# A two-layer attention and expert kernel: each row's chain moved into the next phase's loop, its queries reloaded ahead of the next keys on SyncE's queue

## The chip, the cores and the metric

The kernel runs on one core of one Trainium2 chip. The metric is the device time of one execution in microseconds, the median of several.

## The reference

x is 8 rows (batch) of 512 tokens of 256 numbers, the context 8 rows of 1024. Cut to what matters, in float32:

```python
# layer 0
q, k, v = x @ wq.T, ctx @ wk.T, ctx @ wv.T             # 16 heads of 16
att = softmax(where(mask, q k^T / 4, -inf))            # per head
x1 = x + (att v) @ wo.T                                # attention is given layer-normalized x
h = layernorm(x1)
p = softmax(h @ gate_w.T); take the top 2 of 8 experts, weights to a sum of 1
x2 = x1 + sum_e weight_e * (silu(h @ gate_e) * (h @ up_e)) @ down_e
# layer 1: the same attention with biases and another mask, then
#   64 experts, top 8, at most 128 tokens each, and a shared expert of width 512
#   that every token passes: x + shared * sigmoid(h @ shared_gate_w) + routed
```

The masks leave few context tokens active. Of the four chunks of 256 keys one is active in either layer, so every loop over chunks runs once with these inputs.

## The kernel before, in words

Both layers run through the same code, `rows(l)`, one copy on each engine, and after each a stage of the experts. `rows` is a pipeline over phases r = -3 to 7 (line 481). In phase r four rows are in work (`rows_of_phase`, line 269): row r+3 gets its queries (q), r+2 its keys and values (k), r+1 the maximum of its scores (a), row r its exp, its weighed values and then the rest of the layer (b).

A phase has two parts on every engine. `scores(l, r)` is a hardware loop over the active chunks. In it PE makes for each of the 16 heads the scores for the maximum (`scores_for_maximum`, 2 halves, line 703; in layer 0 also line 707 with the mask), the transposed scores for exp (`scores_for_exp`, lines 714 and 717), and in between the products with the values (line 730) and row r+2's keys and values (lines 742, 751). DVE reduces each half from PSUM (line 1213; three buffers), ScalarE takes the exp (line 981). GpSimd splits the keys in three bf16 parts (lines 586 to 592).

`rest(l, r)` is straight code behind the loop, the chain of row r: the transposes of the summed outputs (line 802), the normalization by DVE (line 1243), the transposes back and the output product (lines 815, 823), the sum with x (line 1252), a layer norm, whose power is GpSimd's (line 617), transposes and router logits (857, 862), the router and the dispatch by DVE (`router0`, `router1`, `dispatch`), in layer 1 the shared expert (887, ScalarE's silu at 1048, 848, 1313). It also makes row r+3's queries (830, 835, 1026, `queries_split`). The tokens are scattered by GpSimd with indirect DMAs (line 598; 8 a row in layer 0, 32 in layer 1), half of them before the next loop's key work, half behind its power.

SyncE issues the loads, in the order of its program. Queries, keys and values go through DRAM scratch tensors. `q_stack` has two buffers, one for even and one for odd rows; row r+2's queries are loaded into the buffer of row r once the loop of phase r is over and the first output transposes are done:

```python
if row_b is not None:
    sp.wait_ge(z["oT_ps"], row_b * TT + 1)
for g, part in enumerate(PARTS[0]):          # 6 DMAs of 16 partitions, 256 KB each
    sp.dma_start(q_stack[row_k % 2][DH * g:DH * (g + 1), :, :], q_scratch[row_k % B, part]
```

Then come the row of the maxima (line 497, 3 partitions), and in `scores(r + 1)` the keys for the maximum and the keys for exp (`load_keys`, line 429, 6 DMAs of 128 KB each; `k_max` and `k_exp` have one buffer each), the values (454) and the context (461). PE's loop starts with a wait for both sets of keys. In layer 0 ScalarE issues three DMAs a row that fill tables for later (lines 1033, 1037). The expert weights of layer 0 (8) and the first 14 of layer 1 are loaded at the end of phase 6 (lines 511 to 519), behind the keys of phase 7.

In the expert stage of layer 1 (`experts_load`, `experts_add`) each of 64 experts needs its rows and its weights; 50 of the weights are loaded in the stage. The result is added to three tables by indirect DMAs (line 310), and the tables are summed at the end (line 321).

## Time and profile before

| | us |
|---|---|
| median of 3 runs | 2014.92 (2014.47 to 2019.19) |
| profiled execution, its own time | 2012.34 |
| its span in the trace | 2010.5 |
| PE busy | 1399.2 (70%) |
| DVE busy | 932.9 (46%) |
| GpSimd (POOL) busy | 676.1 (34%) |
| ScalarE (ACT) busy | 571.3 (28%) |

By stages: the rows of layer 0 run to about 750 us, their expert stage to 1006, the rows of layer 1 with their scatters to about 1804, their expert stage and the final sums to the end. Busy time counts an engine's instructions and not its waits; a stage is read from the timeline, where each line gives start, length, engine, line, result and operands, and in brackets the idle time before it and what ended it.

### The profile page before, as it was taken

The page shows a single profiled execution, that of the slowest core. Times are in us where ns is not written, and L with a number is a line of the kernel's source. Part 1 is how long each engine was busy: PE and PEld are TensorE (multiplying, and loading weights), DVE is VectorE, ACT ScalarE, POOL GpSimd, SP SyncE. Part 2 cuts the span into 40 slices and gives each one's busy share as a digit, 9 for nine tenths or more (in the row PEclk, how much of TensorE's full clock was granted, in tenths as well). Part 3 has the DMA queues.
Part 4 walks back from the last instruction along what each step waited for, and adds up shares of the span by engine and source line. Part 5 has one row for each costly group of instructions (what it writes and reads, how often), then busy time and mean ns, then how long its engine had stood idle before and what let it go on. Part 6 is the DMA issues. An engine that isn't in the chain of part 4 may idle for free. (4 is left out here: it accounts for less than half of the span.)

```text
span 2010.5 us, 28386 instructions
## 1 busy us (share of the span) xinstructions
PE 1399.2 (70%) x7953; PEld 890.6 (44%) x7998; DVE 932.9 (46%) x2523; ACT 571.3 (28%) x1059; POOL 676.1 (34%) x620
## 2 busy tenths in 40 slices
PE   0368687787687656999825588888789788736760
PEld 0244454454444325787612245544545444425550
DVE  7254565665554332333315476576575562402220
ACT  0213333333233222222111344344253243202220
POOL 0000111211111116444411113735537326466562
PEclk9778898898797787999966799899998897869995
DMA  3453764864845624555525575572552713119998
GB/s 95 88 104 85 138 118 142 169 123 140 166 94 127 242 74 111 85 85 85 83 89 94 95 148 136 150 172 92 98 112 40 130 40 106 35 41 266 267 205 170
DMA packets 162478, 243.42 MB, mean 121 GB/s; under 512 B 25115, under 2 KB 137417, under 8 KB 157736
## 3 DMA queue, kind: packets, MB, share of 16 engines
q1 hardware_dynamic: 107400, 175.17, 38.7%
q0 software_dynamic: 38176, 47.72, 12.4%
q10 hardware_dynamic: 16768, 18.91, 3.2%
q8 instruction: 64, 1.05, 0.2%
q14 instruction: 70, 0.57, 0.1%
HBM read 146.02 MB, written 134.76 MB: 140 GB/s over the span
## 5 line engine op out<-in xcount | busy, mean ns | idle before, releaser
L1213 DVE TENSOR_REDUCE mxu<-sc 128x2 f32<-128x512 f32 x512 | 326.1, 685 | 209.8 <-PE sc L707 142.2
L598 POOL DMA_INDIRECT slot_rows<-xw_row,slots x320 | 320.8, 1002 | 243.5 <-DVE tok_f L1430 149.7
L981 ACT ACTIVATE work<-yy 128x512 f32<-128x512 f32 x512 | 279.4, 595 | 360.5 <-PE yy L714 141.5
L703 PE MATMUL sc<-k_max,q_stack 96*128 96x256 bf16 (+1 forms) x1024 | 219.1, 289 | 82.6 <-DMA k_exp<-key_scratch 17.5
L714 PE MATMUL yy<-q_stack,k_exp 102*128 102x512 bf16 x512 | 190.3, 405 | 12.9 <-ACT work L981 3.7
L703 PEld LDWEIGHTS sc<-k_max,q_stack 96*128 96x128 bf16 (+1 forms) x1024 | 96.2, 101 | 175.7 <-issue 111.8
L629 POOL DMA_INDIRECT row_table<-work,idx x72 | 111.1, 1543 | 109.0 <-DVE work L1494 98.4
L730 PE MATMUL mm<-work,v_now 128*32 128x512 f32 x1024 | 134.3, 608 | 7.0 <-ACT work L981 7.0
L613 POOL TENSOR_TENSOR rstd_front<-var_front,half 128x4 f32<-128x4 f32 x16 | 16.6, 1035 | 349.9 <-DVE var_front L1183 349.9
L906 PE MATMUL sc<-work,fore 128*128 128x256 f32 x576 | 132.6, 384 | 2.2 <-issue 1.5
L707 PE MATMUL sc<-ident_b,mask 128*128 128x128 bf16 x1024 | 129.0, 225 | 0.0
L887 PE MATMUL sc<-xnT,mask 128*128 128x512 f32 x256 | 126.6, 652 | 0.0
L906 PEld LDWEIGHTS sc<-work,fore 128*128 128x128 f32 x576 | 110.0, 192 | 20.3 <-issue 4.3
L707 PEld LDWEIGHTS sc<-ident_b,mask 128*128 x1024 | 103.6, 101 | 20.2 <-issue 1.8
L617 POOL TENSOR_TENSOR rstd<-var,half 128x4 f32<-128x4 f32 x16 | 16.3, 1022 | 269.7 <-DVE var L1183 269.7
L835 PE MATMUL sc<-fore,wq 128*128 128x512 f32 x128 | 80.3, 785 | 17.8 <-ACT fore L1015 17.8
L830 PE MATMUL sc<-consts,fore 128*128 128x128 f32 x128 | 22.7, 335 | 90.2 <-ACT fore L1009 90.1
L371 DVE TENSOR_TENSOR work<-sc,work 128x128 f32<-128x128 f32 x64 | 18.6, 291 | 141.9 <-ACT work L364 141.9
L717 PE MATMUL yy<-mask,ident_b 128*128 x211 | 82.5, 391 | 0.0
L714 PEld LDWEIGHTS yy<-q_stack,k_exp 102*128 102x128 bf16 x512 | 50.9, 100 | 70.3 <-ACT work L981 45.6
L329 PE MATMUL mm<-consts,work 128*128 128x128 f32 x128 | 27.9, 302 | 76.4 <-DMA work<-slot_rows 76.3
L887 PEld LDWEIGHTS sc<-xnT,mask 128*128 128x128 f32 x256 | 52.8, 212 | 61.5 <-issue 61.5
(223 smaller groups left out, 2238.7 us busy)
## 6 DMA issues: line engine op xcount, KB each, us to landing
q_stack<-q_scratch SPq DMA_DIRECT2D x96, 256.0 KB, 8.7
fore<-in_w SPq DMA_DIRECT2D x64, 384.0 KB, 5.6
q_scratch<-fore SPq DMA_DIRECT2D x48, 256.0 KB
k_max<-k_scratch SPq DMA_DIRECT2D x96, 128.0 KB, 11.7
k_exp<-k_scratch SPq DMA_DIRECT2D x96, 128.0 KB, 13.5
slot_rows<-blank ACTq DMA_DIRECT2D x8, 1284.0 KB, 17.3
work<-slot_rows SPq DMA_DIRECT2D x64, 160.5 KB, 4.2
work<-slot_rows SPq DMA_DIRECT2D x37, 265.0 KB, 3.1
```

What stands on the lines that cost most here:

```text
L598: pool.indirect_dma_start(out=slot_rows[l], out_offset=bass.IndirectOffsetOnAxis(ap=slots[b % 2][:, t, k:k + 1].bitcast(U32), axis=0), in_ ...
L629: pool.indirect_dma_start(out=row_table[0], in_=out0[:, j, :], in_offset=None, out_offset=bass.IndirectOffsetOnAxis(ap=idx0[:, j:j + 1].bi ...
L703: last = pe.matmul(sc_a[v % 3][:, t, :], q_a[0:rows, h, columns], k_max[0:rows, h, :], start=True, stop=bool(l))
L707: last = pe.matmul(sc_a[v % 3][:, t, c * P:(c + 1) * P], mask0[:, ds(mask + c, 1), columns].rearrange("p c t -> p (c t)"), ident_b[:, :], ...
L714: last = pe.matmul(sc_b[c], k_exp[0:ROW_END, h, c * P:(c + 1) * P], q_b[0:ROW_END, h, :], start=True, stop=bool(l))
L717: last = pe.matmul(sc_b[c], ident_b[:, :], mask0[:, ds(mask + c, 1), :].rearrange("p c t -> p (c t)"), start=False, stop=True)
L730: last = pe.matmul(m_pv[g % 2][32 * j:32 * j + 32, :], v_now[:, k, 4 * g + j, :], probs[:, 4 * (g % 2) + j, k, :], start=(k == 0), stop=(k ...
L835: last = pe.matmul(sc_q[:, m, :], wq[l][:, k, m * P:(m + 1) * P], xnT_front[:, k, :], start=(k == 0), stop=(k == KD - 1))
L887: last = pe.matmul(sc[:, j % 2, half_ * 512:half_ * 512 + 512], gu_s[:, k, m * P:(m + 1) * P], xnT[:, k, :], start=(k == 0), stop=(k == KD ...
L906: last = pe.matmul(sc[:, half_, m * 512:m * 512 + 2 * P], gu0[:, e, k, f:f + P], xgT0[:, k, :], start=(k == 0), stop=(k == KD - 1))
L981: act.activation(probs[:, h % 8, c, :], sc_b[c], ACT.Exp).then_inc(z["exp_done"], 1)
L1213: dve.tensor_reduce(mxu[:, 2 * (v % 2):2 * (v % 2) + 2, v // 2], sc_a[v % 3], AX.X, ALU.max).then_inc(z["a_read"], 1)
```

## The change

The pipeline gets a fifth row: in phase r the row r-1 (c) goes through its chain inside the loop, spread over the heads, and there is one more phase (r = -3 to 8). The queries (q) are made in the loop too. Only `between` is left behind the loop: the maximum's transposes, the outputs' transposes (line 802's), and DVE's normalization.

- PE, DVE and ScalarE run the pieces at fixed heads. On PE: heads transposed at head 0, output product at 1, keys at 0 and 1, values at 2 and 3, front transposes at 4 and 5, rows transposed at 6, queries at 7 and 9, logits at 8, positions at 12; in layer 1 gate products at 9, 11, 13, 15 and up products at 10, 12, 14 and behind the heads, the shared product last. ScalarE's silus stand behind the exps of heads 10, 12, 14 and behind the last one.
- PSUM is dealt out anew: two buffers for the maximum instead of three, one bank for the weighed values instead of two, two banks (`tail`) for the chain.
- The queries of row r+2 are loaded behind phase r's loop program on SyncE, in two halves of 8 heads (12 DMAs of 128 KB), ahead of phase r+1's keys. The maxima's row, the row's store and layer 0's fills are issued by ScalarE between the loops.
- Expert weights: they are loaded ahead of the phase's keys, at phase 6 (6 of layer 0, 12 of layer 1), layer 1's next 7 at phase 7 and 9 at phase 8, which go into the query, key and output buffers. So layer 1 has places for 28 and loads 36 in the stage; layer 0's last 2 come behind the last phase.
- GpSimd zeroes the output sum, and scatters row r-2 whole, behind its work of the loop. In the expert stage the token numbers are copied apart so that a row buffer comes free earlier; the second side table is added when the first is done as a whole.

```diff
+    PHASES = range(-3, B + 1)
+    EW_FORE = 12
+    EW = EW_FORE + 16
+        W0_FORE = 6
-            return [l * B + k if 0 <= k < B else None for k in (r + 1, r, r + 2, r + 3)]
+            return [l * B + j if 0 <= j < B else None for j in (r + 1, r, r + 2, r + 3, r - 1)]
@@ SyncE
+                def weights_ahead(r):
+                    if r == B - 2:
...
+                        for e in range(EW_FORE if l else W0_FORE):
+                            expert_weights(sp, l, e)
+                    if r == B - 1:
...
+                        for e in range(EW_FORE, EW_FORE + 7) if l else ():
+                            expert_weights(sp, l, e)
+                    if r == B and l:
...
+                        for e in range(EW_FORE + 7, EW):
+                            expert_weights(sp, l, e)
+                def queries_in(r):
+                    _, row_b, row_k, _, _ = rows_of_phase(l, r)
+                    if row_k is None:
+                        return
+                    if row_b is not None:
+                        wait_apart(sp, z["b_scores"], past("b_scores", in_all(sp, ahead, in_layer(sp, n, r + 1)) * UNITS))
+                    wait_apart(sp, z["q_spilled"], in_all(sp, ahead, in_layer(sp, n, r + 3)) * Q_SPILLS + 16)
+                    for half_ in range(2):
+                        heads = slice(half_ * (H // 2), (half_ + 1) * (H // 2))
+                        for g, part in enumerate(PARTS[0]):
+                            sp.dma_start(q_stack[row_k % 2][DH * g:DH * (g + 1), heads, :],
+                                         q_scratch[row_k % B, part][:, heads, :]).then_inc(z[f"q_stacked_{half_}"], 16)
+                for r in PHASES:
+                    weights_ahead(r)
+                    scores(r)
+                    queries_in(r)
@@ TensorE, inside the loop over heads
+                        if row_c is not None:
+                            if h == 0:
+                                heads_transposed(u_c, own_c)
+                            elif h == 1:
+                                for c in range(2):
+                                    output_product(u_c, c)
+                            elif h == 6:
+                                rows_transposed(u_c)
+                            elif h == 8:
+                                logits(u_c)
+                            elif h == 12:
+                                positions(u_c)
+                            if l and h >= 9:
+                                if h % 2:
+                                    shared_gate(u_c, own_c, (h - 9) // 2)
+                                else:
+                                    shared_up(own_c, (h - 10) // 2)
...
+                        if row_q is not None:
+                            if h in (4, 5):
+                                front(u_q, h - 4)
+                            elif h in (7, 9):
+                                queries(u_q, (h - 7) // 2)
@@ ScalarE, inside the loop over heads
+                            elif h == 5:
+                                row_normalized(u_c)
+                            elif h == 6:
+                                for k in range(KD):
+                                    row_kept(u_c, k)
+                            elif h == 9:
+                                router_exp(u_c)
+                            if l and h > 9 and h % 2 == 0:
+                                shared_silu(own_c, (h - 10) // 2)
@@ ScalarE, between the loops
+                    act.dma_start(q_stack[row_a % 2][ROW_MAX:ROW_END, :, :], mT[:, :]).then_inc(z["max_rows"], 16)
+                if row_c is not None:
...
+                    act.dma_start(tokens(row_table[l], row_c), x[:, :, :]).then_inc(z["row_stored"], 16)
+                    if l == 0:
...
@@ VectorE, inside the loop over heads
+                            elif h == 8:
...
+                                (router0, router1)[l](row_c, u_c, st)
+                            elif h == 12:
+                                dispatch(row_c, u_c, l, st)
+                            if l and h >= 11 and h % 2:
+                                shared_act(own_c, (h - 11) // 2)
+                    if row_a is not None:
+                        maximum(st)
```

## Rows read from the trace of the kernel before

**Rows 1.** Busy time by stage: us, engines (instructions), granted clock, DMA share, GB/s
```profile
430.00:464.00 34.00, 17.05 (x98) 11.98 (x98) 20.54 (x86) 7.97 (x12) 6.03 (x6) 0.76 0.98 184
...
464.00:507.90 43.90, 42.31 (x330) 24.74 (x336) 23.79 (x42) 18.45 (x34) 7.44 (x8) 0.95 0.33 103
...
1325.00:1375.00 50.00, 39.83 (x162) 25.03 (x162) 28.93 (x90) 13.79 (x21) 28.21 (x28) 0.93 0.69 143
...
1375.00:1406.00 31.00, 29.09 (x176) 13.43 (x176) 22.75 (x37) 18.47 (x35) 13.04 (x14) 0.94 0.32 96
```

**Rows 2.** Timeline, layer 0 loops (start, length, wait before); the page's line 703
```profile
464.04 0.39 PE L703 MATMUL sc<-k_max,q_stack 96*128 96x256 bf16 x1 [1.93 <-issue]
...
505.45 0.21 DVE L1218 TENSOR_TENSOR mx<-mx,mxu 128x64 f32<-128x64 f32 x1
...
631.32 1.29 DVE L1213 TENSOR_REDUCE mxu<-sc 128x2 f32<-128x512 f32 x2 [0.48 <-PE sc L707]
...
L703 PE MATMUL sc<-k_max,q_stack 96*128 96x256 bf16 (+1 forms) x1024 | 219.1, 289 | 82.6 <-DMA k_exp<-key_scratch 17.5
```

**Rows 3.** Timeline: queries issued and first score, both layers; and busy time of that gap
```profile
130.73 2.69 SPq L493 DMA_DIRECT2D q_stack<-q_scratch  x6
...
159.53 0.39 PE L703 MATMUL sc<-k_max,q_stack 96*128 96x256 bf16 x1 [14.59 <-DMA k_exp<-k_scratch]
...
1109.86 2.66 SPq L493 DMA_DIRECT2D q_stack<-q_scratch  x6
...
1136.61 1.03 PE L703 MATMUL sc<-k_max,q_stack 99*128 99x256 bf16 x4 [17.49 <-DMA k_exp<-key_scratch]
...
132.00:159.00 27.00, 8.54 (x16) 4.09 (x16) 5.14 (x6) 5.04 (x7) 0.93 (x1) 0.56 1.01 133
```

**Rows 4.** DMA queues from 444 to 456 us: packets, MB, share of the engines
```profile
q1 hardware_dynamic: 446, 1.64, 86.9%
...
q10 hardware_dynamic: 24, 0.03, 1.0%
```

**Rows 5.** Timeline: pieces of the chain
```profile
430.17 1.94 PE L802 MATMUL sc<-consts,ot 128*128 128x128 f32 x16 [0.90 <-DVE ot L1203]
...
441.51 5.19 PE L835 MATMUL sc<-fore,wq 128*128 128x512 f32 x8 [1.11 <-ACT fore L1015]
...
458.40 0.18 DVE L1336 TENSOR_REDUCE small<-r 128x4 f32<-128x32 f32 x1 [6.14 <-ACT r L1042]
...
462.51 0.19 DVE L1370 TENSOR_TENSOR xw_row<-r,small 128x32 f32<-128x32 f32 x1
...
1337.33 3.70 PE L835 MATMUL sc<-fore,wq 128*128 128x512 f32 x8 [1.11 <-ACT fore L1015]
...
1350.35 1.28 ACT L1048 ACT_TABLE_LOAD   x1
...
1357.48 7.11 PE L887 MATMUL sc<-xnT,mask 128*128 128x512 f32 x16
...
1366.01 7.17 PE L848 MATMUL yy<-fore,work 128*128 128x256 f32 x32 [1.41 <-DVE work L1435]
```

**Rows 6.** Timeline: one scatter of layer 1
```profile
1381.15 0.97 POOL L598 DMA_INDIRECT slot_rows<-xw_row,slots  x1 [0.30 <-issue]
```

**Rows 7.** Timeline and busy time: the fills' issue, the expert weights' load
```profile
448.67 9.42 ACTq L1037 DMA_DIRECT2D side<-blank  x1
...
672.90:690.00 17.10, 5.55 (x24) 5.05 (x24) 3.78 (x27) 1.25 (x2) 5.14 (x5) 0.51 1.00 383
```

**Rows 8.** Timeline: the last slots of layer 0
```profile
749.85 0.17 DVE L1430 TENSOR_SCALAR tok_f<-tok_f 128x4 f32<-128x4 f32 x1
```

**Rows 9.** Expert stage, 1805 to 1955 us: an addition's issue, queue, weight loads
```profile
1806.78 1.59 POOL L310 DMA_INDIRECT side<-work  x1 [0.30 <-issue]
...
q1 hardware_dynamic: 15264, 28.87, 60.8%
...
fore<-in_w SPq DMA_DIRECT2D x50, 384.0 KB, 5.4
```

More of the change, by code:

```diff
@@ L46, in fill, with finish @@
         self.engine.sem_inc(self.sem, self.stride - self.n)
+    def finish(self):
+        assert self.n < self.stride
+        if self.n:
+            self.settle()
+        self.engine.sem_inc(self.sem, self.stride - self.n)
 def build(nc, a, out):
@@ L511, in rows @@
+                        if row_q is not None:
+                            wait_apart(sp, z["q_split"], past("q_split", u_q + 1))
+                            for part in range(3):
+                                sp.dma_start(q_scratch[row_q % B, part].rearrange("d (m h) t -> h d m t", m=KD),
+                                             q_parts[:, part, :, :]).then_inc(z["q_spilled"], 16)
+                def weights_ahead(r):
                     if r == B - 2:
-                        n, ahead = chunks(sp, l)
@@ L521, in _ @@
+                for r in PHASES:
+                    weights_ahead(r)
+                    scores(r)
+                    queries_in(r)
+                if not l:
+                    wait_apart(sp, z["o_ps"], in_all(sp, ahead, n * B) * 2)
+                    for e in range(W0_FORE, E0):
+                        expert_weights(sp, l, e)
             rows(0)
@@ new lines, in queries @@
+                def queries(u, m):
+                    if m == 0:
+                        pe.wait_ge(z["front_kept"], u * 2 + 2)
+                    else:
+                        pe.wait_ge(z["q_kept"], past("q_kept", u * 2 + 1))
+                    for k in range(KD):
+                        last = pe.matmul(kv, wq[l][:, k, m * P:(m + 1) * P], xnT_front[:, k, :],
+                                         start=(k == 0), stop=(k == KD - 1))
+                    last.then_inc(z["q_ps"], 1)
@@ new lines, in shared_gate @@
+                def shared_gate(u, own, j):
+                    if j == 0:
+                        pe.wait_ge(z["router_sub"], past("router_sub", u + 1))
+                    else:
+                        pe.wait_ge(s["silu_ready"], own * SHK + j)
+                    for k in range(KD):
+                        last = pe.matmul(t_gate, gu_s[:, k, j * P:(j + 1) * P], xnT[:, k, :],
+                                         start=(k == 0), stop=(k == KD - 1))
+                    last.then_inc(s["gate_ready"], 1)
@@ L921, in rows @@
             def rows(l):
-                for r in range(-3, B):
-                    if r > -3:
-                        scores(l, r)
-                    rest(l, r)
+                n, ahead, _ = chunks(pe, l)
+                first = None if l else first_chunk(pe, 0)
+                for r in PHASES:
+                    scores(l, r, n, ahead, first)
+                    between(l, r, n, ahead)
             rows(0)
@@ L1059, in rows @@
             def rows(l):
-                for r in range(-3, B):
-                    if r > -3:
-                        scores(l, r)
-                    rest(l, r)
+                n, ahead, _ = chunks(act, l)
+                for r in PHASES:
+                    scores(l, r, n, ahead)
+                    between(l, r, n, ahead)
             rows(0)
@@ L1401, in router1, with dispatch @@
                 st.settle()
-            def dispatch(b, l, st):
+            def dispatch(b, u, l, st):
                 n = E[l]
@@ L1497, in _ @@
             for l in range(2):
-                pro.step(dve.tensor_copy(tok_f[:, :], consts[:, C_TOK:C_TOK + TT]))
-                pro.settle()
-                for r in range(-3, B):
-                    if r > -3:
-                        scores(l, r)
-                    rest(l, r)
+                n_chunks, ahead, ahead_of_phases = chunks(dve, l)
+                for r in PHASES:
+                    scores(l, r, n_chunks, ahead, ahead_of_phases)
+                    between(l, r, n_chunks, ahead)
                 if l == 0:
```

1022 lines of the change are left out of this document (534 added, 488 removed).

## The prediction

> **What bounds the kernel now.** I read the stages first, then the timeline of one period, then the queue that feeds it. In the first layer one row is handled in 77.9 us: 34.0 us of chain and 43.9 us of loop [rows 1]. The reader is to see three things there. In the chain PE is busy for 17.05 us of 34, in the loop for 42.31 of 43.9. The DMA share is the other way round: 0.98 in the chain, 0.33 in the loop. So the chain is the time in which the next loop's operands arrive, and the loop is the time in which PE works. In the second layer the split is 50.0 us of chain (PE 39.83, it holds the shared expert) and 31.0 of loop (PE 29.09). Both PE figures are at a mean granted clock of 0.76 to 0.95.
>
> A row's loop is bound by PE in the first layer: two reductions take 1.29 us and wait 0.48 for PE, so a head takes 1.77 us; from the first score to the last maximum it is 505.45 - 464.04 = 41.4 us [rows 2]. There is one chunk per row (1024 executions of line 703 are 2 layers x 8 rows x 64 of one chunk [rows 2]), so each hardware loop runs once.
>
> **What the change does to a period.** The chain (about 30 steps over four engines) is spread over the 16 heads of the next loop. What is left between loops is the maximum's transposes, 16 transposes of the outputs and their normalization. Most of the wait of PE in the chain should go, 17 us in the first layer. But one thing must stay between loops: the reload of a query buffer. Row r+2's queries go where row r's lie, which the exp scores of loop r read until its last head. Before, this load (6 x 256 KB), the keys for the maximum (6 x 128 KB) and for exp (6 x 128 KB) ran beside the chain. Afterwards they start when the last exp score is done, go down SP's queue one behind the other, and the next loop begins with waits for both sets of keys. Nothing but the short stretch between loops, and in the second layer the end of the shared expert, lies beside them.
>
> **The price of the reload (G).** Two phases of the trace show this sequence uncovered. Queries issued at 130.73, first score at 159.53, released by the exp keys after 14.59 us of idle PE: 28.8 us. In the second layer 1136.61 - 1109.86 = 26.75 us. The engines were full meanwhile (share 1.01) and moved 133 GB/s [rows 3]. That is 3.15 MB; at 133 GB/s it is 23.7 us, the lower bound. Splitting the queries into 12 issues of 128 KB does not alter the bytes, and their pieces become as long as the keys' already are. I take G = 26.5, the nearer of the two rows, with 23.7 and 28.8 as ends.
>
> In the first layer ScalarE's queue now also starts the fills (1284 KB and 2 x 512 KB) and the row's store in this gap. The row of 444 to 456 shows such a contest: SP's queue q1 had 86.9% of the engines and ScalarE's q10 1.0%, so the fills waited instead [rows 4]. I add nothing to G for them. The Trainium skill (DMA: Bandwidth & Descriptors, Queues, rings and completion order) says that an engine goes round its queues packet by packet; the fills' packets are small beside the keys', which fits the row in direction, and with half the bandwidth each G would rise by about 20 us in the first layer. The fills then run in the first microseconds of the loop, against the values, the front rows and the context (1.3 MB), which PE needs in head 0.
>
> **The first layer's loop to its last exp score (S).** Before: 41.4 us. Added on PE is the chain's 17.05 us without the 2.3 us that stay between loops (1.94 for line 802 and the maximum's transposes) and with line 835 at the full clock level: 5.19 us was at a mix of 1.2 and 2.4 GHz, 3.70 at 2.4 [rows 1, 5]. That is 13.2 us, so 54.6. PE and DVE run in order and the score buffers are now two, so a late step stops the scores. Walking head by head I find these stops: context not landed when PE reaches the keys in head 0, 2 to 4 us; normalized row not ready at head 6, 1.2; the router, whose DVE part after its exp takes 462.51 + 0.19 - 458.40 = 4.3 us [rows 5] and stands ahead of the reductions that free the buffers of head 10, 3.1; the query split behind it, 1.2; dispatch, 0.5. With 8.4 us S = 63. Bounds: no stop at all, 54.6; every stop doubled, 71. The DVE work itself (44 us a period) hides under PE. Period 63 + 26.5 = 89.5 against 77 (76.7 on average over the four full ones), 12.8 more.
>
> **The second layer.** Of the chain's 39.83 us PE, line 848 (7.17) and the last quarter of the gate and up products (7.11 us for 16, so 3.6 for a fourth of 32) come after the last exp score, and 2.3 stays between [rows 1, 5]. Into the heads go 26.8 us; the loop was 29 to its last exp score. 55.8 would be the sum; the loop was held by DVE, so some of it fits in: 52. Stops: router 3, context 1, and the table loads. ScalarE loads a table of 1.28 us whenever Exp and Silu change place [rows 5]: two a row before, eight now, since each silu stands between two heads' exps, 3.2 us each with the silu. PE's products between cover most; I count 3. S = 59, bounds 52 and 70. After it PE still has 17 us (the last gate and up products, the last value products, line 848, DVE's addition, line 802), which cover two thirds of G. Period 59 + 26.5 + about 1 = 86.5 against 81.2, 5.3 more. POOL is busy for 41.3 us a period [rows 1]; with 0.30 us behind each of a row's 32 scatters [rows 6] that is 51, inside 86.
>
> The table row here is followed by a wait for PE, so it doesn't show when a function could have run. The Trainium skill (ScalarE: Activation LUTs, What ACT_TABLE_LOAD costs) gives 1283 ns and a drain of about 1380 ns for each switch. By it eight switches take 11 us more than the row's length a phase, and seven such phases 77 us: 2222.
>
> **The ends of the layers**, where the pipeline gains a phase.
> - Start of layer 0: queries now go through two halves, their spill and reload stand behind one another. Loop of phase 0 starts at 174 instead of 159.5; without a chain it takes 50 to the last score; phase 1 starts at 250.5 instead of 236.5: +14.
> - Four full phases: 4 x 12.8 = +51, phase 5 at 608.5.
> - Phase 5 (no queries of its own) 57.5, then G, and the expert weights (6 x 768 KB), which now stand ahead of the keys on SP's queue; at 383 GB/s [rows 7] 12.5 us. Phase 6 starts at 705, 83 later than before.
> - Phase 6: 49 and 8; phase 7 (exp and chain) 41; the new phase 8 holds nothing but the chain: 39, of it up to 10 us because ScalarE is held while it issues the fills (9.42 us) [rows 7]. Slots ready at 842; before 749.9 [rows 8]. Layer 0: +92, bounds +10 and +150.
> - Layer 1, relative to its own start: phase 0 begins 6 later and phase 1 8 earlier (no shared expert between them), four phases +21, phase 5 with 12 weights ahead of the keys +17, phase 6 -6. In phase 8 nine more weights stand ahead of x's load, and two scatters of rows 6 and 7 follow its chain: +37. Sum +61, bounds -10 and +140.
> - Expert stage: 14 of the 50 weights that it loads are in before it. q1 has 60.8% of 150 us for 28.87 MB, so 5.5 MB are 17 us; POOL's additions (1.59 + 0.30, 64 of them) allow no less than about 120 us for a stage of 155 [rows 9]. -17, between -10 and -30.
>
> **Sum.** Profiled execution 2012.3 us (span 2010.5) + 92 + 61 - 17 = 2148. The median of the runs is 2.6 us above that execution, 0.13%; I predict 2150.
>
> **Rivals.**
> 1. *Loops swallow the chain.* The stops vanish behind buffered work, S = 54.6 and 52, and G is 23.7. Periods 78.3 and 76: +6 and -21 over the full phases; ends +15 instead of +85; with the expert stage 1995, faster. For it: PE's idle time is real, 17 and 10 us a row. Against it: the first layer would only break even, and it needs every wait met in time. It decides at a mean of the two periods below about 79. Chance 0.09.
> 2. *Stops pile up.* The late step of one engine is the next one's, and the silu switches cost their drain: S = 70 and 70. Fourteen loops at about 9 us: 2148 + 126 = 2270. For it: PE and DVE strictly in order, two buffers for three. Against it: the walk finds most steps ready. Chance 0.17.
> 3. *Same mechanism, smaller.* S = 58 and 55, ends at half: 2075. Chance 0.14.
> 4. *The reload is hidden anyway*, because the wait sits earlier than I read it. The wait's value is all exp scores up to row r, so only the second layer's tail hides any. Then about 2012. Chance 0.02.
>
> **Chances.** The forecast 0.58 (2100 to 2210). No change is within 0.3%, what a measurement here can tell, 2009 to 2021: 0.03. Faster 0.09, slower 0.88. The range takes in rival 3 and the lower part of 2: 2060 to 2240.
>
> **What would show it.** After: in steady phases PE's first score is released by the exp keys, with 15 to 20 us of idle PE in layer 0 and 5 to 10 in layer 1; the last exp score and the queries' issue lie within 1 us; issue to first score is 24 to 29. Loops of 63 and 59; eight table loads a row in layer 1. Phase 6 starts 12 us later than its neighbours' rhythm. Expert stage near 138 us. Wrong if periods are under 77 and 81, if the first score waits for nothing, or if the gap is far from 26.

## The result and the profile after

The changed kernel takes 2133.24 us (median of 4 runs, 2120.82 to 2138.68) against 2017.06 of the kernel before beside it (2014.47 to 2020.8): a ratio of 1.0566, 95% interval 1.0512 to 1.062. It is slower by 5.7%; the forecast was 2150. The profiled execution took 2138.68 us, its span is 2136.9; against the 2010.5 of before that is 126.4 us more.

The page's group of PE's scores for the maximum says where PE waits now (busy us, mean ns, idle us ahead of them and what ended most of it), and the timeline shows it at single loops (start, length, engine, line, idle before).

```profile
L759 PE MATMUL sc<-k_max,q_stack 96*128 96x256 bf16 (+1 forms) x1024 | 228.0, 294 | 386.1 <-DMA k_exp<-k_scratch 168.0
```

```profile
423.69 0.39 PE L759 MATMUL sc<-k_max,q_stack 96*128 96x256 bf16 x1 [21.57 <-DMA k_exp<-k_scratch]
430.45 1.10 PE L801 MATMUL mm<-fore,wk 128*128 128x256 f32 x4 [1.46 <-DMA fore<-in_ctxT]
468.26 0.28 PE L759 MATMUL sc<-k_max,q_stack 96*128 96x256 bf16 x1 [3.15 <-DVE mxu L1430]
471.25 0.28 PE L759 MATMUL sc<-k_max,q_stack 96*128 96x256 bf16 x1 [0.90 <-DVE mxu L1430]
483.69 6.57 SPq L559 DMA_DIRECT2D q_stack<-q_scratch  x12
508.41 0.39 PE L759 MATMUL sc<-k_max,q_stack 96*128 96x256 bf16 x1 [19.98 <-DMA k_exp<-k_scratch]
695.88 0.39 PE L759 MATMUL sc<-k_max,q_stack 96*128 96x256 bf16 x1 [35.76 <-DMA k_exp<-k_scratch]
...
1453.48 1.03 PE L759 MATMUL sc<-k_max,q_stack 99*128 99x256 bf16 x4 [11.55 <-DMA k_exp<-key_scratch]
1508.53 6.57 SPq L559 DMA_DIRECT2D q_stack<-q_scratch  x12
1534.35 1.03 PE L759 MATMUL sc<-k_max,q_stack 99*128 99x256 bf16 x4 [9.20 <-DMA k_exp<-key_scratch]
```

Before, this group had 82.6 us of idle time ahead of it [rows 2]. Now it has 386.1. In layer 0, 20 to 25 us of it come at the start of each of the loops 1 to 5, and 35.76 at that of loop 6, which the expert weights precede. The last exp score of the loop that begins at 423.69 ended at 483.19. Half a microsecond later SyncE issues the queries, and 24.7 us after that the keys for exp release the next score.

The stages of one period in each layer, loop and gap (us, busy PE, PEld, DVE, ACT, POOL with their instructions, granted clock, DMA share, GB/s):

```profile
423.70:483.20 59.50, 53.80 (x398) 33.91 (x398) 36.44 (x108) 26.71 (x52) 13.46 (x14) 0.95 0.30 98
483.20:508.40 25.20, 4.41 (x37) 2.38 (x36) 4.69 (x17) 1.49 (x3) 1.80 (x1) 0.65 0.98 197
1453.50:1508.20 54.70, 51.14 (x262) 26.82 (x262) 40.30 (x103) 35.13 (x61) 34.94 (x36) 0.97 0.37 119
1508.20:1534.40 26.20, 14.98 (x77) 9.87 (x78) 7.99 (x24) 6.33 (x8) 6.86 (x7) 0.89 1.00 194
```

Beside [rows 1]: the loops are now what the chain and the loop were together for PE, 90% and 93% full. The gap of layer 0 has the chain's DMA share (0.98), but PE works 4.4 us in it instead of 17. That is the change in one line: the work left the stage in which the operands arrive, and the operands still arrive there. Over the phases 1 to 4 of layer 0 the loops take 57.7, 58.2, 59.5 and 62.7 us to their last score and the gaps behind them 30.5, 26.8, 25.2 and 27.5, a period of 87.0 against 76.7. In layer 1 the loops take 54.7 to 55.4 and the gaps 26.2 to 29.2, a period of 82.7 against 81.2.

Where the 126.4 us lie, by the starts of the loops and the last instructions of the stages:

| | predicted | measured |
|---|---|---|
| layer 0 to phase 1 | +14 | +14.0 |
| its four full phases | +51 | +41.4 |
| phase 5 and its gap | +18 | +18.7 |
| phases 6 to 8, last slots (830.7) | +9 | +6.8 |
| experts of layer 0 | 0 | 0 |
| layer 1 to phase 1 | -8 | -7.3 |
| its four full phases | +21 | +6.3 |
| phase 5 and its gap | +17 | +16.5 |
| phase 6 | -6 | -6.0 |
| phases 7 and 8 to the last scatter (1936.6) | +37 | +52.4 |
| experts of layer 1 and sums | -17 | -16.3 |
| sum | +136 | +126.5 |

### The profile page after: what moved, and what is told of

It is laid out like the page before. It is cut to its first block and busy times, and to the rows that moved or that the text cites. A ratio compares the mean times of both kernels' runs of the same rounds, so it can differ in the third digit from the quotient of the medians.

```text
span 2136.9 us, 29913 instructions
## 1 busy us (share of the span) xinstructions
PE 1389.9 (65%) x7998; PEld 890.5 (42%) x7998; DVE 885.9 (41%) x2547; ACT 655.2 (31%) x1214; POOL 698.1 (33%) x636
## 3 DMA queue, kind: packets, MB, share of 16 engines
q8 instruction: 64, 1.05, 0.2%
## 5 line engine op out<-in xcount | busy, mean ns | idle before, releaser
L759 PE MATMUL sc<-k_max,q_stack 96*128 96x256 bf16 (+1 forms) x1024 | 228.0, 294 | 386.1 <-DMA k_exp<-k_scratch 168.0
L661 POOL DMA_INDIRECT slot_rows<-xw_row,slots x320 | 314.2, 982 | 114.1 <-issue 94.9
L772 PE MATMUL yy<-q_stack,k_exp 102*128 102x512 bf16 x512 | 189.5, 409 | 11.5 <-ACT work L1161 5.2
L625 POOL TENSOR_TENSOR rstd_front<-var_front,half 128x4 f32<-128x4 f32 x16 | 16.5, 1029 | 439.7 <-DVE var_front L1349 439.7
L673 POOL MEMSET ot<- 128x2048 f32 x16 | 28.9, 1805 | 368.5 <-PE sc L1005 368.5
L763 PE MATMUL sc<-ident_b,mask 128*128 128x128 bf16 x1024 | 135.3, 231 | 0.0
L775 PE MATMUL yy<-mask,ident_b 128*128 x256 | 104.0, 406 | 0.0
L1033 PE MATMUL yy<-fore,work 128*128 128x256 f32 x288 | 70.5, 388 | 11.3 <-DVE work L1659 11.0
L772 PEld LDWEIGHTS yy<-q_stack,k_exp 102*128 102x128 bf16 x512 | 52.8, 104 | 54.4 <-ACT work L1161 24.7
L834 PE MATMUL mm<-fore,wq 128*128 128x512 f32 x128 | 70.1, 675 | 7.8 <-ACT fore L1100 2.7
L341 POOL DMA_INDIRECT side<-work,eid x42 | 64.7, 1541 | 25.0 <-DVE work L410 20.4
L898 PE MATMUL sc<-xnT,mask 128*128 128x512 f32 x128 | 66.2, 641 | 5.3 <-ACT work L1141 3.4
L632 POOL TENSOR_TENSOR rstd<-var,half 128x4 f32<-128x4 f32 x16 | 16.5, 1033 | 161.5 <-DVE var L1349 161.5
L801 PE MATMUL mm<-fore,wk 128*128 128x256 f32 x128 | 45.2, 492 | 32.3 <-DMA fore<-in_ctxT 31.9
```

The source lines that it names most:

```text
L661: pool.indirect_dma_start(out=slot_rows[l], out_offset=bass.IndirectOffsetOnAxis(ap=slots[b % 2][:, t, k:k + 1].bitcast(U32), axis=0), in_ ...
L759: last = pe.matmul(sc_a[v % 2][:, t, :], q_a[0:rows, h, columns], k_max[0:rows, h, :], start=True, stop=bool(l))
L763: last = pe.matmul(sc_a[v % 2][:, t, c * P:(c + 1) * P], mask0[:, ds(mask + c, 1), columns].rearrange("p c t -> p (c t)"), ident_b[:, :], ...
L772: last = pe.matmul(sc_b[c], k_exp[0:ROW_END, h, c * P:(c + 1) * P], q_b[0:ROW_END, h, :], start=True, stop=bool(l))
L775: last = pe.matmul(sc_b[c], ident_b[:, :], mask0[:, ds(mask + c, 1), :].rearrange("p c t -> p (c t)"), start=False, stop=True)
L834: last = pe.matmul(kv, wq[l][:, k, m * P:(m + 1) * P], xnT_front[:, k, :], start=(k == 0), stop=(k == KD - 1))
```

## The experiments

All times are medians beside runs of the kernel before on the same chip; the ratio to these (R) compares across the groups, and 0.01 of it is 20 us. The changed kernel has R = 1.0566 (1.0512 to 1.062). The gap is told from the last exp score to the next first score, the loop from its first to its last score.

### Is the gap volume? The second half of the queries late

The edit in outline:

```diff
-   queries_in(r): halves 0 and 1, then scores(r + 1): k_max, k_exp, v, x_front, ctx, x
+   queries_in(r): half 0,         then scores(r + 1): k_max, k_exp, v, x_front, ctx, x, half 1
```

> The changed kernel, but the second half of each query reload (heads 8 to 15, 0.79 MB) is issued behind the keys, the values, the front rows, the context and x instead of ahead of the keys. Theory A (the gap between loops is the volume that stands ahead of the first score, 3.15 MB): it falls by 0.79 / 3.15, from 27.5 and 27.8 us to about 21.5, in six phases of layer 0 and six of layer 1 and once more in each; 14 x 6 = 84 us, the whole about 2050; the half itself lands before head 8 asks for it. Theory B (the gap is a chain of latencies, or the keys' packets set it and the queries come along): the gap stays above 26 and the whole within 10 us of the changed kernel. Theory C (the volume only moves): the first score comes 6 us earlier, but PE then waits for the context in head 0 or for the half at head 8 as long as it won; the whole 2110 to 2135.

Measured: 2064.63 us, R 1.0278 (1.0243 to 1.0313), below the changed kernel by 68.6 us of the medians or 58 by the ratios.

```profile
483.12 0.39 PE L763 MATMUL sc<-k_max,q_stack 96*128 96x256 bf16 x1 [16.95 <-DMA k_exp<-k_scratch]
564.58 0.39 PE L763 MATMUL sc<-k_max,q_stack 96*128 96x256 bf16 x1 [16.68 <-DMA k_exp<-k_scratch]
```

```profile
460.90:483.10 22.20, 4.44 (x38) 2.38 (x36) 4.73 (x17) 1.53 (x3) 1.80 (x1) 0.71 0.98 200
```

The first two rows, of the timeline, are the first scores of two loops in layer 0; the third, of the busy time by stretch, is the gap ahead of the first of them. The gap is 21.7 to 22.2 us there, 5.6 less than the 27.5 of the changed kernel. The expectation said 6; a full quarter of the gap, the share of 0.79 in 3.15 MB, would be 6.9. In layer 1 it is 18.6 to 22.2, but three of the loops grow from 54.8 to 57.2 us: the row of the maxima, which ScalarE sends behind the loop, is then the last to land (1.8 to 3.1 us of PE's idle time ahead of the first exp score), and one first score waits for VectorE's normalization and no longer for a load. Theory A holds for the gap. For the whole it said 84 us, 15 more than the medians and 26 more than the ratios show. The three longer loops of layer 1 explain 7 of these; where the rest went stays open.

### Do the fills cost in the gap?

The edit in outline:

```diff
-   ScalarE, between the loops: 3 fills (2.3 MB)
+   SyncE, in the loop, behind the store of the values: 3 fills
```

> The changed kernel, but layer 0's three fills a row (2.3 MB) are issued by SyncE inside the loop, behind the store of the values and ahead of the queries' spill, where the engines are at a share of 0.21, instead of by ScalarE between the loops. In the changed kernel's trace ScalarE's queue has 29.7% of the engines in the gap from 484 to 508 us, where I had costed it at nothing. Theory A (as predicted, the fills only take what the loads leave): the gap of layer 0 stays at 27 to 28 us; only the two last phases gain, where x waits 9 to 14 us behind fills, so 2110 to 2130. Theory B (the fills take a share of the engines from the loads): layer 0's gap falls by up to 29.7% of 24 us, 7 us, to about 20.5, in seven phases, 49 us, with the ends 2070 to 2085. Layer 1's gap (27.8) has no fills and stays in both.

Measured: 2112.43 us, R 1.0486 (1.0416 to 1.0557). This interval overlaps that of the changed kernel, so the whole time shows no gain for certain; the gap is told from the trace. The queues in the gap, changed kernel from 484 to 508 us and this one from 479 to 503 (packets, MB, share of the engines):

```profile
q1 hardware_dynamic: 841, 3.45, 71.6%
q10 hardware_dynamic: 1170, 1.33, 29.7%
```

```profile
q1 hardware_dynamic: 900, 3.64, 91.3%
q10 hardware_dynamic: 579, 0.57, 11.1%
```

The fills are gone from ScalarE's queue (what is left is the row's store), SyncE's queue has the engines almost alone, and the gap is 26.1, 26.0, 25.5 and 26.8 us over four phases, where two other kernels with the fills in place have 26.5 (the runs without silu and with the weights behind) and the changed one 27.5. So the fills cost between 0.4 and 1.4 us a gap, not the 7 of their share, and single gaps of one kernel differ by more than that (25.2 to 30.5). Theory A holds.

My row for this had shown 1.0% for that queue [rows 4]. It shows hardly a contest: it ends at 456 us, when the fills had moved 24 packets, and the last of them was being issued until 458.1 [rows 7]. In the next 8 us of the kernel before, 456 to 464, ScalarE's queue had

```profile
q10 hardware_dynamic: 1402, 1.68, 72.9%
```

A contest can be seen in the changed kernel. From 486 to 492 us SyncE's queue is almost alone, from 492 to 500 the fills run beside it:

```profile
q1 hardware_dynamic: 200, 0.80, 99.6%
...
q1 hardware_dynamic: 256, 1.05, 50.7%
q10 hardware_dynamic: 824, 0.89, 54.1%
```

With 99.6% of the engines SyncE's queue moved 0.80 MB in 6 us, 133 GB/s; with 50.7% it moved 1.05 MB in 8 us, 131 GB/s. The loads do not slow down when their share is halved; a packet of theirs took 0.48 us in the first stretch and 0.25 in the second (share times length times 16 engines, by packets). The Trainium skill (DMA: Bandwidth & Descriptors, Queues, rings and completion order) has an engine go round its queues packet by packet. The two shares of 50.7 and 54.1% agree with that in kind; the time that halved turns would cost does not show. What the loads are bound by instead, no run here settles. In the trace, phase 6 of layer 0 begins 14.3 us earlier (7.6 in its gaps, one of which was the 30.5, and 6.6 in loops that happened to be shorter), and from its first score to the last scatter it is 139.8 instead of 145.8 us.

### Weights behind the phase's loads

```diff
     for r in PHASES:
-        weights_ahead(r)
         scores(r)
+        weights_ahead(r)
         queries_in(r)
```

> The changed kernel, but the expert weights of phases 6, 7 and 8 are issued behind the phase's other loads instead of ahead of them. Theory A (weights ahead of the keys lengthen the gap by their volume): phase 6 begins 12.5 us earlier after phase 5 in layer 0 and 16 in layer 1; in phase 8 of layer 1 x is loaded 5 us earlier and lands without nine weights before it, so its layer norm, for which GpSimd waits with 56 scatters, comes 10 to 14 us earlier. Together 39 to 43 us: 2090 to 2098, the experts' stage as long as before. Theory B (the weights' transfer is only moved, and the next phase's keys or the experts' stage pay for it): under 20 us, 2113 or more.

Measured: 2093.73 us, R 1.0419 (1.0384 to 1.0454), below the changed kernel by 39.5 us of the medians or 30 by the ratios. The gap of phase 6 falls from 41.0 to 25.3 us in layer 0 and from 40.9 to 27.7 in layer 1, and the end of layer 1 tells the rest. Changed kernel, phase 8 of layer 1:

```profile
1845.21 2.24 SPq L324 DMA_DIRECT2D q_stack<-in_w  x5
1850.11 0.38 SPq L510 DMA_DIRECT2D x_row<-row_table  x1
1863.71 1.04 POOL L632 TENSOR_TENSOR rstd<-var,half 128x4 f32<-128x4 f32 x1 [17.47 <-DVE var L1349]
1864.95 1.04 POOL L661 DMA_INDIRECT slot_rows<-xw_row,slots  x1 [0.20 <-issue]
```

With the weights behind:

```profile
1801.04 0.38 SPq L510 DMA_DIRECT2D x_row<-row_table  x1
1801.70 2.23 SPq L324 DMA_DIRECT2D q_stack<-in_w  x5
1811.35 1.04 POOL L632 TENSOR_TENSOR rstd<-var,half 128x4 f32<-128x4 f32 x1 [6.05 <-DVE var L1349]
```

GpSimd stands at its power and waits for VectorE's variance, 17.47 us before and 6.05 now. Behind that wait, in its order, are 56 scatters, 24 of a row that has long been ready: 56 x 1.28 us, the last at 1935.6. So the whole wait goes to the end. From phase 7's first score to the last scatter it is 141.0 us against 153.2. The three places add to 42 us in the trace, where Theory A said 39 to 43, and the median lies in its range. Theory A holds.

### The switches of ScalarE's table

```diff
-   act.activation(silu[:, j % 2, :], t_gate, ACT.Silu)
+   act.activation(silu[:, j % 2, :], t_gate, ACT.Copy)
```

> The changed kernel with the shared expert's silu of layer 1 replaced by a plain copy, so its shared expert has no silu and the output is another one; ScalarE then never leaves Exp's table inside the rows. In the changed kernel's trace a switch there and back is 1.28 us of load, 0.60 of silu and 1.28 of load with 0.02 us between them, and PE waits for ScalarE only 0.3 to 0.7 us a row at those places. Theory A (the loads lie under PE's products): the second layer's loops stay at 54 to 55 us to their last score, at most 1 us shorter, the ends of the rows a few us shorter; the whole is 0 to 15 us below the changed kernel, 2118 to 2133. Theory B (the switches stand on the path, eight of 1.28 us a row): each of the eight phases is 8 to 10 us shorter, the whole 2055 to 2070. The Trainium skill (ScalarE: Activation LUTs, What ACT_TABLE_LOAD costs) adds a drain of about 1380 ns to each switch; by it the gain would be up to 20 us a phase and the whole about 1975.

This kernel leaves out the silu, so its output differs. Measured: 2119.78 us, R 1.0522 (1.0471 to 1.0572); in the whole time the two cannot be told apart, in the trace they can. Table loads: 65 in the changed kernel, 8 here. The loops of layer 1 take 53.9 us on average (53.1 to 54.5) against 54.8 (54.4 to 55.4). What the loads look like in the changed kernel, on ScalarE:

```profile
1494.81 1.28 ACT L1161 ACT_TABLE_LOAD   x1
1496.10 2.16 ACT L1161 ACTIVATE work<-yy 128x512 f32<-128x512 f32 x4
1498.28 1.28 ACT L1141 ACT_TABLE_LOAD   x1
1499.58 0.60 ACT L1141 ACTIVATE work<-sc 128x512 f32<-128x512 f32 x1
1500.19 1.28 ACT L1161 ACT_TABLE_LOAD   x1
1501.63 0.60 ACT L1161 ACTIVATE work<-yy 128x512 f32<-128x512 f32 x1 [0.16 <-PE yy L772]
```

The first exp starts 0.01 us after its load and waits for nothing, the silu 0.02 us after its own, the next load 0.01 us after the silu; the last exp waited 0.16 us for PE. A switch costs 1.28 to 1.30 us of ScalarE, and eight of them under 1 us of the row. My 3 us for them was too much, and Theory A holds. The drain of about 1380 ns that the Trainium skill adds to each switch (ScalarE: Activation LUTs, What ACT_TABLE_LOAD costs) does not show between these rows, and the measurement decides.

### The operands in halves

This splits what the change left between the loops. The exp scores of head 7 free half of each operand, 8 heads before the loop ends. The edit in outline:

```diff
+   in the loop, behind the store of the values, once head 7 is scored:
+       queries, k_max, k_exp of the next loop, heads 0 to 7       (12 + 6 parts of half the heads)
+   in the next loop, behind x_front, ctx, v and x:
+       the same for heads 8 to 15; PE waits for them at head 8
-   behind the loop: queries, then k_max, k_exp, v, x_front, ctx, x
```

> The changed kernel with all three operands of the next loop (queries, keys for the maximum, keys for exp) loaded in halves of 8 heads: the first halves (1.57 MB) in the loop once head 7 has been scored, where the engines have a share of 0.21 in layer 0 and 0.37 in layer 1, the second halves behind the values, the context and x, needed at head 8. It is written for one chunk a row, as these inputs have. Theory A (the gap is nothing but the volume ahead of the first score): what stays is the row of the maxima and the normalization, about 10 us in layer 0 (the changed kernel's gap of phase 7, which has no queries or keys for the maximum to load, is 9.4) and 18.5 in layer 1 (the tail of the shared expert, seen as 18.6 in the run with the late half). Layer 0 gains 24 to 27 less 10 in six gaps and 31 in phase 6, layer 1 about 9 in six and 22 in phase 6: some 200 us less, 1930, or up to 1970 if weights ahead of x and the context cost stops in phase 6. Theory B (the loads inside the loop come late or slow the loop's own loads, and the time shows up as stops at head 0 or 8): the loops grow by more than half of what the gaps lose, over 2030.

> As the version with halves, and the expert weights of phases 6, 7 and 8 issued behind the phase's other loads. In the version with halves the weights stand ahead of values, context and x in phases 6 and 8, no longer ahead of the first score. Theory A: 10 us less in phase 6 of either layer, since x no longer waits for 4.7 and 9.4 MB, and 10 in phase 8 of layer 1, 20 to 30 together, 1900 to 1910. Theory B (x isn't late with weights ahead, only phase 8 counts): 10 us, 1920.

> As the version with halves and weights behind, and layer 0's fills issued by SyncE in the loop, behind the store of the values and ahead of the first halves. Theory A (a fill between the loops still delays x, the context and the row of the maxima in the two last phases and the context in head 0): 5 to 15 us less than the version without it. Theory B (2.3 MB ahead of the first halves, at some 190 GB/s, take the 12 us that these need before the loop ends): layer 0's gaps grow by up to 8 us in six phases, 20 to 50 us more.

Measured: with halves 1852.73 us, R 0.9203 (0.915 to 0.9255); with the weights behind as well 1843.49, R 0.9164 (0.9122 to 0.9206); with the fills in the loop too 1821.03, R 0.9041 (0.8997 to 0.9085). The loop and the gap in both layers, for the last of them:

```profile
335.50:394.00 58.50, 53.92 (x400) 34.14 (x397) 37.91 (x114) 26.47 (x52) 15.21 (x15) 0.94 0.66 181
394.00:399.10 5.10, 4.28 (x39) 2.45 (x38) 3.25 (x12) 1.52 (x3) 0.00 (x0) 1.00 0.26 79
1199.40:1252.90 53.50, 49.90 (x264) 25.64 (x261) 41.65 (x109) 35.29 (x62) 36.71 (x37) 1.00 0.67 181
1252.90:1269.70 16.80, 14.77 (x77) 9.89 (x78) 6.52 (x19) 6.05 (x8) 5.03 (x6) 1.00 0.31 109
```

and what SyncE does inside that loop of layer 0 (start, us to issue, line, count):

```profile
339.93 2.66 SPq L479 DMA_DIRECT2D q_stack<-q_scratch  x6
342.87 2.65 SPq L461 DMA_DIRECT2D k_max<-k_scratch  x6
345.56 2.84 SPq L461 DMA_DIRECT2D k_exp<-k_scratch  x6
...
363.56 5.43 SPq L479 DMA_DIRECT2D q_stack<-q_scratch  x6
369.28 2.63 SPq L461 DMA_DIRECT2D k_max<-k_scratch  x6
371.96 2.73 SPq L461 DMA_DIRECT2D k_exp<-k_scratch  x6
```

The same bytes now go in the loop: its DMA share is 0.66 instead of 0.30 and the loop of this phase is not longer for it (58.5 us against 59.5 in the changed kernel). The gap is 5.1 us in layer 0 and 16.8 in layer 1, and PE works 4.28 and 14.77 us of it. From phase 2 to phase 6 the period of layer 0 is 64.0 us with halves alone and 61.7 with the other two edits, against 87.0 (phases 1 to 5) and, before, 76.7; in layer 1 it is 69.9 and 69.8 against 82.7 and 81.2. The period of phase 1 is longer, 70.7 us in layer 0 and 77.5 and 81.4 in layer 1.

Theory A holds and was too careful: it said 1930 for the first version, 77 us more than measured. I had taken 10 and 18.5 us for what stays in the gap. Only the exp scores need the row of the maxima, so the first score waits for nothing. I had also left out the beginnings: in layer 0 the first loop starts 20 us earlier (101.4 for 121.4), and the first two gaps of layer 1, which have no shared expert beside them, fall from 22.9 and 28.1 us to 3.1 and 5.1. In layer 1 the loops of phases 2 to 4 are also 1.3 us shorter (53.4 for 54.8), at a granted clock of 1.00 instead of 0.97 in the rows of layer 1; the gap ahead of them has 1.00 too, where the changed kernel's had 0.89. The clock is a small part of the whole: PE's busy time falls from 1389.9 us in the changed kernel to 1366.8 with all three edits.

Part of Theory B came true as well. The page of the last version has this group for the exp scores:

```profile
L782 PE MATMUL yy<-q_stack,k_exp 102*128 102x512 bf16 x512 | 183.2, 396 | 42.2 <-DMA q_stack<-mT 35.8
```

In the changed kernel the same scores had 11.5 us of idle time ahead of them. Now they wait 35.8 us for the row of the maxima, 28 of these in phases 0 and 1 of the two layers (7.3, 7.2, 4.5 and 9.1), and the loop of phase 1 grows from 57.7 to 65.6 us in layer 0 and from 55.4 to 64.6 in layer 1. There the second halves are issued right behind the row (the row at 201.51 us, the queries from 201.78), while in phase 3 they come 6 us behind it (333.89 and 339.93). That they hold up the row is likely, but no run here removes it.

The weights behind gave 9 us by the medians, as Theory B of that run says: with halves only phase 8 was left to gain (from phase 7's first score to the last scatter 144.8 us for 153.6). The two ratios overlap. The fills in the loop gave 22 more, above both theories. Layer 0's scatters end at 655.9 instead of 679.3, 7 us of it by phase 6 (it begins that much earlier) and the rest after it. That fits fills which no longer hold up x and the row of the maxima there; no run separates it.

### What the experts' stage gained by

Three kernels put back what the stage had changed, and a fourth changes it in the fastest version.

```diff
# 14 weights ahead
-   EW = EW_FORE + 16
+   EW = EW_FORE + 2
# the row buffer's wait (alone, and together with 14 weights)
    sp.wait_ge(s["ey_ready"], e - EU + 1)
+   sp.wait_ge(ey_added[(e - EU) % NT], (e - EU) // NT * 16 + 32)
```

> The changed kernel with places for 14 expert weights of layer 1 as before, 12 at phase 6 and 2 at phase 7, so 50 are loaded in the experts' stage and none in phase 8. Theory A (as predicted, the stage was held by its weights): from the last scatter to the end 200 us become 216, and phase 8's x lands 10 to 12 us earlier, since nine weights no longer stand ahead of it; the whole 4 to 6 us above the changed kernel, near 2138, the two opposite. Theory B (the stage got shorter by the copied token numbers or the order of the sums and not by the weights): the stage stays at 200, the whole near 2122.

> The changed kernel with one wait of the kernel before put back: in the experts' stage SyncE reloads a row buffer only when the addition that read its token numbers has landed, as if these weren't copied apart. With 14 weights ahead the additions took 141.0 us, in the changed kernel with 28 138.3, before the change 158.0; so the weights explain 2.7 us of 19.8. Theory A (the row buffers came free too late): the additions take 152 to 158 us again, the whole 14 to 20 us above the changed kernel, 2145 to 2155. Theory B (the additions themselves go faster because their numbers come from another tile, and the wait is met in time): they stay at 138 to 141 and the whole at 2120 to 2135.

> The changed kernel with both undone: 14 weights ahead and the row buffers held until their additions have landed. Put back alone, the weights lengthened the additions by 2.7 us and the wait by 9.1. Theory A (these two are the whole difference, and they add to more than their sum since rows and weights share the queue and its order): 155 to 160 us of additions as before the change, the whole near 2142. Theory B (the two just add): 150 us; then some 8 us of the 19.8 come from elsewhere, as the addition's numbers in another tile.

> As the version with halves, weights behind and fills in the loop, with 19 weights of layer 1 ahead instead of 28 (none in phase 8), and the final sums chained piece by piece as in the kernel before, not table by table. The sums took 47.6 us before and 51.3 after the change. Theory A (the table-wise wait costs 3.7 us, the number of weights ahead next to nothing): additions 2 us longer at most, sums back at 47 to 48, phase 8 0 to 5 us shorter; the whole 1 to 7 us below the version it is made from, 1814 to 1820. Theory B (the sums differ by where their tables' rows lie, not by the wait): sums stay at 51, the whole 1818 to 1826.

Measured, from the first of the 64 additions to the first sum, and from there to the end:

| | us | R | additions | sums |
|---|---|---|---|---|
| kernel before | | 1 | 158.0 | 47.6 |
| changed | 2133.24 | 1.0566 | 138.3 | 51.2 |
| 14 ahead | 2121.73 | 1.0536 | 141.0 | 51.0 |
| row buffer's wait | 2140.05 | 1.0644 | 147.4 | 50.9 |
| both | 2137.17 | 1.06 | 158.5 | 51.2 |
| halves, weights, fills | 1821.03 | 0.9041 | 137.7 | 51.2 |
| the same, 19 ahead, sums by piece | 1826.31 | 0.9085 | 142.1 | 47.6 |

The first addition and the first sum of the run with both:

```profile
1928.88 1.58 POOL L341 DMA_INDIRECT out<-work,eid  x1 [10.99 <-DVE work L410]
...
2087.34 6.84 POOL L352 DMA_DIRECT2D out<-side  x8 [2.47 <-DMA out<-work,eid]
```

Undone together, the two give the 158 us of before back; alone they give 2.7 and 9.1. The additions take 135.6 to 139.3 us in the kernels whose stage is that of the changed one, so the 2.7 are hardly more than this spread, while the 20.2 of both lie far beyond it. Their effects don't add: Theory A of that run holds. A likely reason is that rows and weights go down SyncE's queue in one order, so that a late row buffer holds up the weights behind it as well; that is argued, not shown. The wait alone fits neither of its theories (147.4, where one said 152 to 158 and the other 138 to 141).

The sums' table-wise order costs 3.6 us (51.2 against 47.6); the number of weights does not do it, since with 14 ahead the sums took 51.0. In the run with 14 ahead the stage did not grow by 16 us, and phase 8 was 8.4 us shorter (144.8 against 153.2 from phase 7's first score), so its median is 11.5 below the changed kernel's, with ratios that overlap. Theory B holds: the weights alone did not make the stage shorter. The version with 19 ahead is not faster: it gains 3.6 us in the sums, as its Theory A said, and loses 4.4 in the additions, where that theory had 2 at most.

### The router cut in two

```diff
     elif h == 8:
-        (router0, router1)[l](row_c, u_c, st)
+        (router0, router1)[l](row_c, u_c, st, 0)      # up to the subtraction (l = 1: the choice)
+    elif h == 10:
+        (router0, router1)[l](row_c, u_c, st, 1)      # behind ScalarE's exp
```

> The version with halves, weights behind and fills in the loop, and VectorE's router cut in two: up to the subtraction (in layer 1 to the choice) at head 8, the rest, which waits for ScalarE's exp, at head 10. The stops of PE behind the router are 2.9 to 4.8 us a row in layer 0 and 0.3 to 2.2 in layer 1, and VectorE waits 2.1 us inside the router for ScalarE in layer 0. Theory A (the stop is that wait and VectorE works on through the rest): 2 us a row in layer 0, 0 to 1 in layer 1: 12 to 24 us less, 1797 to 1809. Theory B (the stop is VectorE's work ahead of the reductions, wherever it stands): the same stop at head 10, 1815 to 1825.

Measured: 1810.32 us, R 0.8987 (0.8957 to 0.9017), the fastest version (like the others with halves written for one chunk a row): 10.1% below the kernel before. Against the version it is made from it is 11 us by the medians, with ratios that just overlap. In layer 0 Theory B holds: PE's stops at the maximum's buffers are 24.3 us from 203 to 560 us against 24.2. The likely reason is that VectorE's 4 us of small instructions stand ahead of the reductions wherever they are put. In layer 1 they are 12.5 us against 19.6 from 1060 to 1500 us, of which 2.1 come back as waits for ScalarE's silus (4.0 for 1.9), and the rows of that layer are 9.1 us shorter in all, against 4.1 in layer 0. The median lies between the two theories.

## Why the prediction was right, and where its steps were not

- **The mechanism** is shown. The reload and the keys between the loops are a gap that PE waits out, its releaser is the exp keys, and taking 0.79 of the 3.15 MB out took 5.6 of its 27.5 us; splitting all three operands made the kernel 8% faster than before, and 10% with the further edits.
- **G = 26.5**: measured 27.5 in layer 0 and 27.8 in layer 1, 1 us more, inside the bounds of 23.7 and 28.8. That the fills add nothing was right to 0.4 to 1.4 us, but by luck more than by reading: the row that I took it from ends when the fills' transfer had just begun.
- **S = 63 and 59 were too long**: measured 59.5 and 54.8. The walk over the heads named the stops that exist, the context in head 0 (1.46 for 2 to 4 us) and the router (3.15 + 0.90 for 3.1 + 1.2, counting the split), and two that do not: the normalized row at head 6 and dispatch. PE's sum without stops, 54.6, was good (53.80 busy). In layer 1 the router's 3 us are 2.25 in eight waits, the context's 1 is 0.37, and the table loads' 3 are under 1. This is the term that failed most: a stop that one of three engines may cover is worth less than its row by row length.
- **The time of a head**, 1.77 us, was read from a loop's part without key work; over the whole loop a head takes 41.4 / 16 = 2.6. The sum used the 41.4, so nothing follows from it.
- **The periods**: 89.5 and 86.5 predicted, 87.0 and 82.7 measured; the sum of four phases is 10 us less in layer 0 and 15 less in layer 1.
- **Phase 8 of layer 1 was too short in my sum**, +37 for +52.4. I counted the weights ahead of x and two rows' scatters, but not that GpSimd's program puts 24 scatters of a finished row behind its wait for the last row's variance. This happens to cancel what S had too much in layer 1: the +61 of that layer is +61.9 by two errors of 15 us.
- **Weights ahead of the keys**: 12.5 us predicted in layer 0 and a gap of 41.0 measured, 13.5 above the others; removed, it fell by 15.7. In layer 1 16.5 for 17.
- **The experts' stage, -17 for -16.3, by the wrong cause.** I gave it to the 14 more weights that are in before it. They alone are worth 2.7 us while the row buffers come free early, and it takes both edits to explain the 20 us; the sums give 3.6 back. The number agrees by luck.
- **The signs to look for** came in kind, two of them larger than said: 20 to 25 us of idle PE in layer 0 (15 to 20 said) and 9 to 12 in layer 1 (5 to 10 said). The queries are issued 0.5 us after the last exp score, the first score comes 24.7 to 30.1 us later (24 to 29 said), the additions take 138.3 us (138 said), and 58 tables are loaded at the silus and the exps behind them.
- **The rivals.** Stops that pile up (2270) did not come; that the loops swallow the chain (1995) is nearly true of layer 1's loops, whose S of 54.8 is closer to its 52 than to my 59, but its G of 23.7 was not reached and its break-even of 79 us for the mean period was missed at 84.9. Two sums in the rivals are off by a few us: the ends that rival 1 lowers to +15 add to +81 in the forecast and not +85, and the 77 us for the drains lead to 2225 and not 2222. Neither bears on the forecast.

## What to carry to other kernels

Moving a chain of work out of the stage in which operands arrive saved nothing here until the operands' arrival was moved too: look in the timeline for what releases the first instruction of the next loop, and count the bytes that stand ahead of it in its queue. A buffer that is read head by head comes free head by head; loading its first half once the middle is passed turned a change that costs 5.7% into one that gains 8%, and 10% with what followed. And an in-order engine that waits for one row should not have finished work of another row behind that wait.

## What was not expected of the hardware

- A load queue moved 133 GB/s with 99.6% of the engines' time and 131 GB/s with 50.7%. The gap with the loads was 26.1 us on average with 91.3% for their queue and 27.5 with 71.6%. The share did not say what the loads would gain from having the rest.
- Twice the DMA share inside a loop (0.66 for 0.30, 181 for 98 GB/s) did not lengthen the loops of the phases 2 to 5; in phases 0 and 1 a small row that was issued just ahead of such loads was waited for 4.5 to 9.1 us.
- A table load on ScalarE is followed by its function after 0.02 us.
